# Compact attention sums, a bias added per tile, and another order around the first expert tile

### What is the reference?

```
x = x + tanh(g0) * (attend(layernorm(x), y) @ Wo + bo)   # 16 heads of 16; 112 main keys and 16 side keys,
                                                         # a softmax for each kind, both contexts added
x = x + tanh(g1) * experts(layernorm(x))
# experts: h = silu(x Wup + bup) Wdown + bdown; for 8 heads the 8 best of 2048 experts by product keys;
#          sum of silu(h . down[e] * softmax weight) * up[e]
```

### Which lines change?

The matmuls with ones now write one row for every head and kind of key, repeated 4 times: 128x128 (`sum_ones` has the four row groups' masks, zero elsewhere, and the matmuls accumulate over i). VectorE inverts these 128x128 (`invert_sums`, between the two halves of the next tile's softmax shift). TensorE spreads the inverses to 128x512 by four matmuls with a 0/1 matrix (`spread_sums`), ScalarE copies them to SBUF (`take_sums`), and VectorE multiplies (`take_context`, now behind the second half). The bias is added per tile in the GpSimd loop, and wt_hi is cleared behind that loop. `fold_keys` moves ahead of the first `turn_qk`. For expert tile 0 the second similarity bank is 0 instead of 4, with the waits that go with it, and `exp_best(0)` is issued earlier on ScalarE.

```diff
-        side_ones = sb("side_ones", [P, 2, HD])
+        sum_ones = sb("sum_ones", [P, RG, RG, 2, 4])
+        spread = sb("spread", [P, RG, P])
...
-        sim_bank = lambda t: (7, 4) if at(t, 0) else (0, 1)
-        xn1_bank = lambda t: 0 if at(t, B - 1) else 3
+        sim_bank = lambda t: (7, 0) if at(t, 0) else (0, 1)
+        xn1_bank = lambda t: 1 if at(t, B - 1) else 3
...  GpSimd
+            pool.memset(sum_ones[:, :, :, :, :], 0.0).then_inc(s("sum_ones_zero"), 1)
+            link(pool.memset(spread[:, :, :], 0.0))
+            for i in range(RG):
+                last = pool.affine_select(out=spread[:, i, :]...)
...
-            pool.tensor_tensor(x1[:, :, :], x1[:, :, :], bo_t[:, :].unsqueeze(1).broadcast_to([P, B, D]), ALU.add).then_inc(s("x1_ready"), 1)
+            def add_bo(t):
+                row = x1[:, bass.ds(t, 1), :]
+                pool.tensor_tensor(row, row, bo_t[:, :].unsqueeze(1), ALU.add).then_inc(s("x1_ready"), 1)
...
                 if there(t):
                     copy_v(t)
+                    add_bo(t)
                 if there(t - 1):
                     rstd_x1(t - 1)
 
+            steps(pool, attention, 2, chain, behind=1)
             pool.memset(wt_hi[:, :, :, :], 0.0).then_inc(s("wt_hi_zero"), 1)
-            steps(pool, attention, 2, chain, behind=1)
...  ScalarE
+            def take_sums(t):
+                act.wait_ge(s("spread_ps"), t + 1)
+                reuse(act, "ctx_t_ready", t)
+                act.activation(sums_all, bank[0], ACT.Copy).then_inc(s("sums_ready"), 1)
...                                       in attention(t)
                 if there(t + 1):
                     take_qk(t + 1)
+                if there(t - 1):
+                    take_sums(t - 1)
                 if there(t):
                     take_prob(t, 0)
                     exps(t, 1)
...                                       in experts(t)
+                if at(t, -1):
+                    exp_best(0)
                 if there(t + 1):
                     part_z(t + 1, 0, 0)
                     part_z(t + 1, 0, 1)
...
-                if at(t, -1):
-                    exp_best(0)
...  VectorE
+            def invert_sums(t):
+                dve.wait_ge(s("pv_ps"), t + 1)
+                reuse(dve, "spread_ps", t)
+                dve.reciprocal(rsum, bank[0][:, 0:P]).then_inc(s("rsum_ready"), 1)
+
             def take_context(t):
-                dve.wait_ge(s("pv_ps"), t + 1)
-                link(dve.reciprocal(rsum, bank[0]))
+                dve.wait_ge(s("sums_ready"), t + 1)
                 reuse(dve, "attn_ps", t)
-                dve.tensor_tensor(ctx_t..., bank[2], rsum, ALU.mult).then_inc(s("ctx_t_ready"), 1)
+                dve.tensor_tensor(ctx_t..., bank[2], sums_all, ALU.mult).then_inc(s("ctx_t_ready"), 1)
...                                       in attention(t)
                     softmax_shift(t, 0)
                 if there(t - 1):
+                    invert_sums(t - 1)
+                if there(t):
+                    softmax_shift(t, 1)
+                if there(t - 1):
                     take_context(t - 1)
-                if there(t):
-                    softmax_shift(t, 1)
...  TensorE
-                for j in range(2 * G):
-                    last = mm(bank[0][32 * j:32 * (j + 1), :], side_ones[:, :, :]..., prob_t..., start=True, stop=True)
+                for i in range(RG):
+                    for j in range(2 * G):
+                        last = mm(bank[0][32 * j:32 * (j + 1), 0:P], sum_ones[:, i, :, :, :]..., prob_t[:, 2 * G * i + j, :],
+                                  start=i == 0, stop=i == RG - 1)
                 last.then_inc(s("pv_ps"), 1)
+
+            def spread_sums(t):
+                pe.wait_ge(s("rsum_ready"), t + 1)
+                for i in range(RG):
+                    last = mm(bank[0][:, i * P:(i + 1) * P], spread[:, i, :], rsum, start=True, stop=True)
+                last.then_inc(s("spread_ps"), 1)
...                                       in attention(t)
                     queries_keys(t + 2)
+                if there(t - 1):
+                    spread_sums(t - 1)
                 if there(t):
                     turn_prob(t, 0)
                 if there(t - 1):
                     project(t - 1)
...
                     context(t)
+                if at(t, -2):
+                    fold_keys()
                 if there(t + 2):
                     turn_qk(t + 2)
...                                       layer_up, similarities, gather
-                    if half == 1 and at(t, 1):
-                        pe.wait_ge(s("top_ready"), 1)
+                if at(t, 0):                                  # similarities
+                    pe.wait_ge(s("x1_done"), B)
+                if at(t, 0):                                  # gather
+                    pe.wait_ge(s("top_ready"), 1)
...
-            steps(pe, attention, 2, behind=1, before={-1: fold_keys})
+            steps(pe, attention, 2, behind=1)
```

More of the change, by code:

```diff
@@ L122, in gated_xattn_peer_kernel @@
         o += B * D * 2
-        rsum = area[:, o:o + 2 * D]
+        rsum = area[:, o:o + P]
+        sums_all = sb("sums_all", [P, RG * P])[:, :]
         wq_sb = area2[:, 0:512].rearrange("p (g n) -> p g n", g=G)
@@ L372, in _ @@
                                base=MAIN - 1, pattern=[[-1, P]], channel_multiplier=P).then_inc(s("side_rows_ready"), 1)
+            link(pool.memset(spread[:, :, :], 0.0))
+            for i in range(RG):
+                last = pool.affine_select(out=spread[:, i, :].rearrange("p (j s d) -> p j s d", j=RG, s=2),
+                                          in_=spread[:, i, :].rearrange("p (j s d) -> p j s d", j=RG, s=2), compare_op=ALU.not_equal, fill=1.0,
+                                          base=-8 * i, pattern=[[-32, RG], [-4, 2], [0, HD]], channel_multiplier=1)
+            last.then_inc(s("spread_ready"), 1)
+            pool.iota(iota_p[:, :], pattern=[[0, 1]], base=0, channel_multiplier=1, allow_small_or_imprecise_dtypes=True)
+            pool.iota(iota_row[:, :], pattern=[[1, P]], base=0, channel_multiplier=0,
+                      allow_small_or_imprecise_dtypes=True).then_inc(s("iota_ready"), 1)
             pool.wait_ge(s("xvar_ready"), 1)
@@ L379, in _ @@
             pool.wait_ge(s("bo_ready"), 1)
-            pool.tensor_tensor(x1[:, :, :], x1[:, :, :], bo_t[:, :].unsqueeze(1).broadcast_to([P, B, D]), ALU.add).then_inc(s("x1_ready"), 1)
-            pool.iota(iota_p[:, :], pattern=[[0, 1]], base=0, channel_multiplier=1, allow_small_or_imprecise_dtypes=True)
-            pool.iota(iota_row[:, :], pattern=[[1, P]], base=0, channel_multiplier=0,
-                      allow_small_or_imprecise_dtypes=True).then_inc(s("iota_ready"), 1)
+            def add_bo(t):
+                row = x1[:, bass.ds(t, 1), :]
+                pool.tensor_tensor(row, row, bo_t[:, :].unsqueeze(1), ALU.add).then_inc(s("x1_ready"), 1)
             def copy_v(t):
@@ L655, in _ @@
                               ALU.mult).then_inc(s("wb_k_ready"), 1)
-            dve.tensor_copy(side_ones[:, :, :], side_mask[:, :].unsqueeze(2).broadcast_to([P, 2, HD])).then_inc(s("side_ones_ready"), 1)
+            dve.wait_ge(s("sum_ones_zero"), 1)
+            for i in range(RG):
+                last = dve.tensor_copy(sum_ones[:, i, i, :, :], side_mask[:, :].unsqueeze(2).broadcast_to([P, 2, 4]))
+            last.then_inc(s("sum_ones_ready"), 1)
             dve.wait_ge(s("gate_ready"), 1)
@@ L704, in softmax_shift @@
                 last.then_inc(s("shifted_ready"), 1)
+            def invert_sums(t):
+                dve.wait_ge(s("pv_ps"), t + 1)
+                reuse(dve, "spread_ps", t)
+                dve.reciprocal(rsum, bank[0][:, 0:P]).then_inc(s("rsum_ready"), 1)
             def take_context(t):
-                dve.wait_ge(s("pv_ps"), t + 1)
-                link(dve.reciprocal(rsum, bank[0]))
+                dve.wait_ge(s("sums_ready"), t + 1)
                 reuse(dve, "attn_ps", t)
-                dve.tensor_tensor(ctx_t[:, :, :].rearrange("p r c -> p (r c)"), bank[2], rsum, ALU.mult).then_inc(s("ctx_t_ready"), 1)
+                dve.tensor_tensor(ctx_t[:, :, :].rearrange("p r c -> p (r c)"), bank[2], sums_all, ALU.mult).then_inc(s("ctx_t_ready"), 1)
             def residual(t):
                 row = x1[:, bass.ds(t, 1), :]
-                if at(t, 0):
-                    dve.wait_ge(s("x1_ready"), 1)
+                dve.wait_ge(s("x1_ready"), t + 1)
                 dve.wait_ge(s("attn_ps"), t + 1)
@@ L737, in attention @@
                 if there(t - 1):
-                    take_context(t - 1)
+                    invert_sums(t - 1)
                 if there(t):
                     softmax_shift(t, 1)
+                if there(t - 1):
+                    take_context(t - 1)
                 if there(t + 2):
@@ L968, in context @@
                 if at(t, 0):
-                    pe.wait_ge(s("side_ones_ready"), 1)
```

(17 more changed lines are left out.)

### Where does the old version spend its time?

How to read it: one execution, slowest core, us unless ns; L and a number is a source line. 1 busy time by engine, 2 the same in 40 slices (tenths; PEclk the granted TensorE clock), 3 DMA queues, 4 the chain that set the end, 5 groups by cost and what they waited for, 6 DMA issues and landing times.

```text
span 447.4 us, 12603 instructions
## 1 busy us (share of the span) xinstructions
PE 354.5 (79%) x4924; PEld 298.4 (67%) x4924; DVE 360.0 (80%) x1157; ACT 215.4 (48%) x460; POOL 26.1 (6%) x49
## 2 busy tenths in 40 slices
PE   0518698779776578574799999999999999993997
PEld 0316466455554457553788989899798898882985
DVE  4773788898899655867986998998989989989680
ACT  1103635544555334353575474664764755744510
POOL 2550001001001100000000000000000000000000
PEclk9856978977989969886899999999999999997999
DMA  7211516000000000013400220400501403105000
GB/s 232 84 31 26 192 53 207 20 0 18 18 0 0 1 0 2 1 48 142 192 3 3 96 110 1 191 11 1 200 0 25 176 0 138 63 0 201 5 14 12
DMA packets 15027, 28.14 MB, mean 63 GB/s; under 512 B 4882, under 2 KB 13332, under 8 KB 13844
## 3 DMA queue, kind: packets, MB, share of 16 engines
q1 hardware_dynamic: 14996, 27.73, 17.9%
HBM read 26.54 MB, written 1.18 MB: 62 GB/s over the span
## 4 chain that ended last, share of the span: by engine, by line
DVE 45%; PE 34%; issue 11%; ACT 5%; DMA 3%; DVEq 1%; SPq 1%; ACTq 0%
PE wide L1137 8%; DVE area L709 6%; PE wide L1118 6%; DVE wt_hi L871 6%; PE bank L986 4%; DVE pick L780 2%; DVE area L836 2%; DVE z_k L847 2%; DVE area L846 2%; DVE side_i L806 2%; PE bank L1118 2%; DVE smax L698 2%; PE bank L1065 2%; PE bank L1146 2%; DMA area<-lo_scratch 2%
## 5 line engine op out<-in xcount | busy, mean ns | idle before, releaser
L1146 PE MATMUL bank<-up_sb,area 128*128 128x256 f32 x256 | 57.2, 382 | 0.7 <-ACT area L562 0.7
L1146 PEld LDWEIGHTS bank<-up_sb,area 128*128 128x128 f32 x256 | 48.0, 190 | 7.0 <-ACT area L562 0.8
L1137 PEld LDWEIGHTS wide<-wt_hi,area 128*128 128x128 bf16 x1536 | 40.3, 96 | 12.8 <-DVE wt_hi L871 8.2
L1137 PE MATMUL wide<-wt_hi,area 128*128 128x32 bf16 x1536 | 41.2, 177 | 8.5 <-DVE wt_hi L871 8.4
L523 ACT ACTIVATE area<-wide 128x512 bf16<-128x512 f32 x72 | 41.1, 600 | 8.6 <-PE wide L1086 6.8
L449 ACT ACTIVATE area<-area 128x1024 f32<-128x1024 f32 x16 | 16.9, 1058 | 48.4 <-DVE area L702 48.4
L836 DVE TENSOR_TENSOR area<-lo_hi_k,iota_row 128x2048 bf16<-128x2048 bf16 x32 | 38.8, 1219 | 1.2 <-issue 1.2
L1118 PE MATMUL wide<-area 128*128 128x32 bf16 x1152 | 31.6, 177 | 5.6 <-DVE area L821 5.2
L871 DVE TENSOR_TENSOR wt_hi<-pick_hi,wt_part 64x1024 bf16<-64x1024 bf16 (+1 forms) x54 | 33.8, 626 | 0.7
L1118 PEld LDWEIGHTS wide<-area 128*128 128x128 bf16 x1152 | 30.2, 96 | 5.9 <-DVE area L821 5.5
L986 PE MATMUL bank<-wo_sb,area 128*128 128x256 f32 x64 | 21.1, 486 | 11.8 <-DVE area L711 11.8
(11 more groups left out here) (161 smaller groups left out, 743.3 us busy)
## 6 DMA issues: line engine op xcount, KB each, us to landing
area<-lo_scratch SPq DMA_DIRECT2D x8, 2048.0 KB, 7.4
up_sb<-up SPq DMA_DIRECT2D x1, 2048.0 KB, 9.2
x<-x SPq DMA_DIRECT2D x1, 1024.0 KB, 6.1
area<-x_t SPq DMA_DIRECT2D x8, 128.0 KB, 2.1
wup_sb<-w_up_t SPq DMA_DIRECT2D x1, 1024.0 KB, 4.9
down_sb<-down_t SPq DMA_DIRECT2D x1, 1024.0 KB, 4.8
out<-y_out SPq DMA_DIRECT2D x8, 128.0 KB, 7.1
area<-w_kv SPq DMA_DIRECT2D x1, 512.0 KB, 3.8
```

What stands on the lines that cost most here:

```text
L1137: last = mm(bank[scatter_bank[q]][:, j * 2 * EC:(j + 1) * 2 * EC], pick_k[:, pair, :], wt_hi[:, part, pair, :], start=part == 0, stop=part ...
L1146: last = mm(bank[2][:, 0:D], wt_e[:, c, :], up_sb[:, c, :], start=c == 0, stop=c == EC - 1)
```

### How fast was the old version?

| | before |
|---|---|
| median of 3 runs | 447.04 us (444.64 to 448.57) |
| the profiled execution | 449.1 us, span 447.4 us |
| busy, share of the span: PE | 354.5 us, 79% |
| DVE | 360.0 us, 80% |
| ACT | 215.4 us, 48% |
| POOL | 26.1 us, 6% |
| DVE reciprocal of the attention sums, 128x512, 8 times | 26.8 us, 3351 ns each |

### What did the forecast say?

VectorE was taken to set the pace at the start and be nearly always busy in attention steps. Start 10.5, steps 4, hand-over 0: 447.0 - 10.5 - 4 + 0 is about 432.5 us; predicted 432, range 424 to 440.

### What happened to the run time?

Change in run time: -5.0%.

| | before | after |
|---|---|---|
| median, runs beside each other | 446.16 us (444.64 to 448.57, 4 runs) | 423.35 us (421.62 to 427.04, 4 runs) |
| the profiled execution, span | 449.1 us, 447.4 us | 423.27 us, 421.6 us |

The changed kernel is faster: the ratio is 0.9495, 95% interval 0.9417 to 0.9573, 22.8 us by the medians. The forecast of 432 us, with 424 to 440 as range, had the direction and most of the mechanism, but too little of the size.

The account below looks back on a forecast made before the run.

Parts of the forecast that it names:

- The start: Kernel start: GpSimd holds two VectorE instructions, about 8.0 us to go; key folding about 3.5 more; some 10.5 us net.
- The new masks: Kernel start: new masks on GpSimd and VectorE cost about 1 us against the gain.
- The steps: Eight attention steps: shorter reciprocal, but exposed projection; each 15.5 us step loses 0.5 to 1.2 us, about 4 in all.
- Stretches at half clock: Attention steps: where the projection runs at half clock, a step loses less than 0.5 to 1.2 us.
- base of 447.0: Whole kernel: the time before the change, from which the predicted gains were subtracted.
- The hand-over and the first expert tile: Attention to experts: about 3 us lost, as much given back by layer_up(1)'s freed wait and earlier exp_best(0); sum 0.
- The queue on ScalarE: Hand-over: ScalarE's copy of the last tile's sums queues behind 2.17 us of silu; part of about 3 us lost.
- The wait for the residual: Hand-over: first similarities now wait for the last tile's residual; part of about 3 us lost.
- The source of the win: Hand-over: layer_up(1)'s freed wait and the earlier exp_best(0) should give back about 3 us.
- The way to slower: Inverse, spreading, copy, product stretch half-clock steps by 2 us; delayed hand-over eats start's gain: about 453 us; slower 0.04.

### Why the prediction fell short

**The main cause of the outcome.** The start and the attention steps wait for VectorE, and the change took stalls and work from it; the first expert tile lost a needless wait. Each part alone, put into the kernel before, gave: the bias add split by tile and the clearing of wt_hi moved behind attention, 7.2 us; the compact sums, 6.5 us; the first expert tile's order, 4.9 us; the folding of the keys in an earlier wait, 4.0 us. These sum to 22.6 of the measured 22.8 us, each with an interval of 2 to 3.5 us to either side.

**The start: right.** The prediction took 10.5 us from two VectorE instructions of 3.02 and 5.41 us, read as held by GpSimd instructions beside them, and from 3.65 us of key folding. Measured: the first reciprocal of sums starts 11.8 us earlier, and the two parts alone gave 7.2 + 4.0 = 11.2 us. With GpSimd's work moved, the two instructions took 0.18 us each. The new masks, put at 1 us against this, moved the first tile's bias_qk by 0.6 (18.06 for 17.43). The clearing of wt_hi still takes 5.22 us, from 156.8 to 162.1, behind attention, but there VectorE runs its maximum searches, which it does not delay: the searches for an index take 0.20 us each beside it, as they do in the kernel before with nothing beside them.

The Trainium skill, page "SBUF — State Buffer", section "Who interferes with whom", has a rule for this: VectorE and GpSimd share one pair of SBUF ports, and a VectorE instruction that needs that pair waits for the whole of the GpSimd instruction in progress; tensor_scalar can need it in a fast mode, an instruction with two SBUF inputs needs it against a GpSimd instruction that reads SBUF, and tensor_reduce never does. The traces agree on each: before, the tensor_scalar at 19.71 and 22.77 end 0.03 and 0.04 us after the GpSimd instruction beside them, while the tensor_reduce at 18.99 takes its usual 0.69 us in the middle of GpSimd's bias add; after, two-input instructions take 0.56 and 0.65 us instead of 0.19 beside a copy and an add. The tensor_scalar at 22.77 is recorded 0.15 us ahead of the memset, while GpSimd's iota still runs; which of the two was issued first the trace does not show.

**The steps: the term that failed.** The prediction said that a step of 15.5 us should lose "0.5 to 1.2 us, less where the projection runs at half clock: about 4 over eight steps". From the first to the last reciprocal, seven steps, the kernel lost 11.3 us (106.2 to 94.9). The terms were sound: 2.5 us less for the reciprocal, 1.99 more for the exposed projection, 0.8 of it covered, which is 1.3 a step. The sum made of them was not. Three things were mis-sized.

- A full step at full granted clock lost 1.21 us (15.49 to 14.28), the top of the prediction's span, yet the sum was taken near its bottom. VectorE's own lines account for it: 2.40 less for the reciprocal (3.35 to 0.95), 1.63 more of waiting for the projection, 0.22 more for ScalarE's copy, and 0.60 less of waiting for the squares, two terms that the prediction did not put into its sum: together -1.15. That the projection took the other half of the gain is shown by the changed kernel with half of the projection's matmuls left out: the wait fell from 1.63 to 0.77 us, the step from 14.28 to 13.41, and the kernel took 415.96 us. Five full steps at 1.21 are 6.0 of the 11.3 us.
- The last two intervals carry no queries for later tiles. They lost 1.45 us (13.76 to 12.31) and 2.4 us (12.78 to 10.37; the latter at a granted clock of 0.73 before and 1.00 after), 3.9 together.
- Stretches at half clock were booked as a loss of the change. They became fewer: the granted clock averaged 0.89 over the steps of before and 0.98 after, and one step of 17.6 us before has none like it after, the longest being 15.3. An estimate from the five full steps, taking what each kernel needs above its undisturbed step (15.49 and 14.28): 2.2 us lost to the clock before, 0.8 after, so 1.4 gained.

With 11 for this term the forecast would have been 425.5 us. Of the 2 us that are then still missing, 0.9 lie in its base of 447.0, where the kernel before took 446.16 beside the changed one.

**The hand-over and the first expert tile: right in sum, the first cause only half named.** The prediction expected 3 us lost, since ScalarE's copy of the last sums would stand behind its silu and the first similarities would wait for the last tile's residual, and as much won back. Measured: 4.6 lost between the last reciprocal and the first top_v (the first maximum search of the experts), 5.0 won behind it. VectorE's product with the inverses comes 6.5 us after the start of the last reciprocal instead of 3.4; these 3.1 us, and 1.5 for a lower granted clock in this stretch (0.89 after, 1.00 before), make up the loss. The queue on ScalarE was the smaller part of the delay: TensorE's layer_up held the spreading for 2.6 us, ScalarE's silu and normalisation the copy for 1.2. The wait for the residual cost nothing: it ended at 154.6, and the similarities started at 157.65, released by ScalarE. In a kernel with both queues turned round, so that layer_up and silu come behind the last tile's sums (422.26 us), the product came 3.6 us earlier, and only about 1 us was left of that at the first top_v at full clock, because layer_up, which the experts also need, then came 2.0 us later. The source of the win was named rightly, the freed wait of TensorE and the earlier exponential: with these alone put into the kernel before, VectorE's 5.33 us of idle time ahead of the sum of the first exponentials (bsum) are gone. No run parts the two.

**The way to slower** (four hand-overs stretch each step by 2 us) did not come: VectorE waits for the copied sums at most 0.5 us in each of the seven steps, since the second softmax shift, about 2.5 us, covers the inverse's way through TensorE and ScalarE.

### What carries over to other kernels?

Look for instructions that take many times what the same line takes elsewhere in the trace, and for what ends together with them on another engine: 8 us of this kernel's start stood in two instructions of 0.18 us. When an instruction on the pacing engine gets shorter, work out the step anew from each engine's waits, those that vanish as well as those that appear: here 2.4 us saved became 1.2, since the order that hides the new chain exposes the projection. And sum a term over the steps as the trace has them, the last ones apart, before it is rounded.

### What did the runs show of the hardware?

A GpSimd memset, which reads nothing, held a VectorE tensor_scalar to its end (5.41 us beside 5.22, and 0.18 with the memset moved away), and the same memset beside VectorE's max and index searches held nothing. A reciprocal of 128x512 from PSUM takes 3.35 us and one of 128x128 0.95 us, so 2.40 us for 384 more columns, while a product of 128x512 takes 0.69 us. The granted TensorE clock over the attention steps was 0.86 to 0.89 in the four kernels with the old sums and 0.98 in the three with the compact sums and the whole projection, one profiled execution of each; why full clock was granted more often stays open.
